# Gated linear attention by levels: diagonal and level 0 in level 1's products, half-width query streams, no carry into level 6

## The diff under test

The diagonal and level 0 no longer have products of their own size. Raw queries are stored with the odd ones last in each group of four; the even queries meet the raw keys in a product of 16 columns (level 0's slot), and the odd raw queries go with level 1's queries into one product of 32 columns, whose keys are level 1's. Levels 2 to 4 stream 16 columns, those of the second halves. All five results lie in one PSUM bank. The span product of level 1 is formed in place in the odd columns of `alpha`. Level 6 takes what it needs unchanged from level 5's tile, and its carry is dropped. The core of the diff (the new layout of the tiles, the waits of ScalarE's copies and the order of calls on ScalarE are cut):

```diff
-KEEPS = 6
+KEEPS = INNER
+CARRIES = OUTER - 1
...
-    owned = [s == t] + [((s >> (l + 1)) == (t >> (l + 1))) & ((s >> l) % 2 == 0) & ((t >> l) % 2 == 1)
-                        for l in range(INNER)]
+    owned = [(s == t) | ((t % 2 == 1) & (s == t - 1))]
+    owned += [((s >> (l + 1)) == (t >> (l + 1))) & ((s >> l) % 2 == 0) & ((t >> l) % 2 == 1) for l in range(1, INNER)]
...
+        NATURAL = [[4, N // 4], [2, 2], [1, 2]]
+        ODD_LAST = [[4, N // 4], [1, 2], [2, 2]]
...
-        RUNS = ((0, 2), (1, 3, 4), (5, 6))
+        RUNS = ((0, 1), (2, 3, 4), (5, 6))
...
-                nc.scalar.copy(q_raw[:, n % 2], src[:]).then_inc(q_set, 1)
+                nc.scalar.copy(view(states, raw_q(n), ODD_LAST), view(src, 0, NATURAL)).then_inc(q_set, 1)
...
+            def carry_odd_k(n):
...
+                nc.scalar.copy(view(states, tile_k(1) + 1, [[2, N // 2]]),
+                               view(states, raw_k(n) + 1, [[2, N // 2]])).then_inc(carry_set, 1)
...
                 carry(n, 5)
-                carry(n, 6)
...
+            def decay_first(n):
...
+                nc.vector.tensor_tensor(view(states, tile_k(1), [[2, N // 2]]), view(states, raw_k(n), [[2, N // 2]]),
+                                        view(alpha, 1, [[2, N // 2]]), ALU.mult)
+
             def span_products(n):
...
+                m = N // 2
+                odd = view(alpha, 1, [[2, m]])
+                nc.vector.tensor_tensor(odd, view(alpha, 0, [[2, m]]), odd, ALU.mult).then_inc(span_set, 1)
...
+            def q_decayed(n):
+                dve.wait_ge(q_set, n + 1)
+                dve.wait_ge(span_set, INNER * n + 1)
+                nc.vector.tensor_tensor(view(states, tile_q(1), NATURAL), view(states, raw_q(n), ODD_LAST),
+                                        view(alpha, 0, NATURAL), ALU.mult).then_inc(decayed, 1)
...
-                nc.vector.copy_predicated(blocks[:].rearrange("p b t -> p (b t)"), owned[:, mask].bitcast(U32),
-                                          of_bank[:, N_IN * at:N_IN * at + N_IN]).then_inc(kept, 1)
+                if k == 0:
+                    at, order, natural = 0, [[ROW, GB], [1, HALF], [HALF, 2]], [[BLOCK, GB], [2, HALF], [1, 2]]
+                elif k == 1:
+                    at, order, natural = 2 * HALF, [[ROW, GB], [2, 8], [1, 2]], [[BLOCK, GB], [4, 8], [1, 2]]
+                else:
+                    w = 2 ** k
+                    groups = N_IN // (2 * w)
+                    at, order, natural = level_at(k), [[w, groups], [1, w]], [[2 * w, groups], [1, w]]
+                to = 2 ** k if k > 0 else 0
+                nc.vector.copy_predicated(view(blocks, to, natural), view(owned, k * N_IN + to, natural).bitcast(U32),
+                                          view(lo_bank, at, order)).then_inc(kept, 1)
...
                     norm_floor(n - 1)
-                    for k in range(LO_KEPT, KEEPS):
-                        keep(n - 1, k)
...
+                    decay_first(n + 1)
                     span_products(n + 1)
                     q_decayed(n + 1)
                 tail_part(n, "late")
-                for k in range(LO_KEPT):
+                for k in range(KEEPS):
                     keep(n, k)
                 if n + 1 < U:
-                    for l in range(1, INNER):
+                    for l in range(2, INNER):
                         decay(n + 1, l)
...
                 if run == RUNS[0]:
                     pe.wait_ge(q_set, n + 1)
-                    pe.wait_ge(q0_set, n + 1)
                     pe.wait_ge(k_set, n + 1)
-                    positive(pe, kept, KEEPS * (n - 1) + LO_KEPT)
-                    block_products(lo_bank, 0, state0[:, 2 + n % 3], q_raw[:, n % 2])
-                if run == RUNS[1]:
                     positive(pe, kept, KEEPS * n)
+                if run == RUNS[2]:
+                    positive(pe, near_out, n)
                     pe.wait_ge(norm_sq_set, n + 2)
...
-                    if l < INNER:
-                        last = block_products(*((hi_bank, l // 2) if l % 2 else (lo_bank, 1 + l // 2)), k, q)
...
+                    if l == 0:
+                        last = block_products(raw_k(n), raw_q(n), [[4, 8], [1, 2]], 0, ROW, HALF)
+                    elif l == 1:
+                        last = block_products(tile_k(1), raw_q(n) + 2, [[tile_q(1) - raw_q(n), 2], [4, 8], [1, 2]],
+                                              HALF, ROW, BLOCK)
+                    elif l < INNER:
+                        last = block_products(tile_k(l), tile_q(l) + w, [[2 * w, BLOCK // (2 * w)], [1, w]],
+                                              level_at(l), HALF, HALF)
...
+                            for s, of in ((0, l), (BLOCK, l - 1)):
+                                row = s + 2 * BLOCK * m
+                                last = mm(hi_bank[row:row + BLOCK, col:col + w],
+                                          view(states, tile_k(of) + T * b + s, [[1, BLOCK]]),
+                                          view(states, tile_q(l - 1) + T * b + w,
+                                               [[tile_q(l) - tile_q(l - 1) + BLOCK, 2], [1, BLOCK]]),
+                                          start=True, stop=True)
```

More of the change, by code:

```diff
@@ L71, in decoder_kernel @@
         N_IN = GB * BLOCK
-        owned = sb("owned", [P, 1 + INNER, N_IN])
+        owned = sb("owned", [P, INNER, N_IN])
         lanes = sb("lanes", [P, 2])
@@ L90, in decoder_kernel @@
         spans = sb("spans", [P, N])
-        q_raw = sb("q_raw", [P, 2, N])
-        state0 = sb("state0", [P, 5, N])
-        states = sb("states", [P, OUTER, 2, N])
+        RAW_Q, RAW_K = 2 * OUTER, 2 * OUTER + 2
+        states = sb("states", [P, 2 * OUTER + 5, N])
         squares = sb("squares", [P, 2, N])
@@ L134, in decoder_kernel @@
         stage_k, stage_g, stage_q = (
-            states[:, 2 * k:2 * k + 2].rearrange("p l a n -> p (l a n)") for k in range(3))
+            states[:, 4 * k:4 * k + 4].rearrange("p l n -> p (l n)") for k in range(3))
         stage_v = v_sb[:].rearrange("p r b h v -> p (r b h v)")
@@ L141, in decoder_kernel @@
         ring = tuple(bank("ring%d" % k) for k in range(4))
-        AT_NEAR, AT_FAR, AT_NORM = 2 * N_IN, 2 * N_IN + 2 * BLOCK, 2 * N_IN + 6 * BLOCK
+        AT_NEAR, AT_FAR, AT_NORM = 0, 2 * BLOCK, 6 * BLOCK
+        HALF = BLOCK // 2
+        ROW = 3 * HALF
         w_hi, w_split, xT_hi, xT_lo = sem("w_hi"), sem("w_split"), sem("xT_hi"), sem("xT_lo")
@@ L156, in decoder_kernel @@
                              "attnT_set", "oT_set"))
-        q0_set, decayed, span_set, kept, norm_sq_set, v_set, o_set = (
-            sem(n) for n in ("q0_set", "decayed", "span_set", "kept", "norm_sq_set", "v_set", "o_set"))
+        decayed, span_set, kept, norm_sq_set, v_set, o_set = (
+            sem(n) for n in ("decayed", "span_set", "kept", "norm_sq_set", "v_set", "o_set"))
         rk_set, rq_set, ln_stat, ln_var, ln_rstd, ln_out = (
@@ L269, in view, with raw_q, raw_k, tile_q @@
             return bass.AP(whole.tensor, whole.offset + start, [list(whole.ap[0])] + dims)
[L271 to L279, removed]
+        NATURAL = [[4, N // 4], [2, 2], [1, 2]]
+        ODD_LAST = [[4, N // 4], [1, 2], [2, 2]]
+        def raw_q(n):
+            return (RAW_Q + n % 2) * N
+        def raw_k(n):
+            return (RAW_K + n % 3) * N
+        def tile_q(l):
+            return 2 * (l - 1) * N
+        def tile_k(l):
+            return tile_q(l) + N
+        def halves(l, w, decays):
+            q, k = tile_q(l), tile_k(l)
             first, second = (q + w, k) if decays else (q, k + w)
-            return view(tensor, first, [[second - first, 2], [2 * w, N // (2 * w)], [1, w]])
-        RUNS = ((0, 2), (1, 3, 4), (5, 6))
+            return view(states, first, [[second - first, 2], [2 * w, N // (2 * w)], [1, w]])
+        RUNS = ((0, 1), (2, 3, 4), (5, 6))
         DONE = {l: j + 1 for j, l in enumerate(l for run in RUNS for l in run)}
-        LO_KEPT = 4
+        def level_at(l):
+            return GB * ROW + (l - 2) * GB * HALF
         def span_at(l):
-            return 0 if l < 2 else 2 * (N // 2 - N // 2 ** l)
+            return 2 * (N // 4 - N // 2 ** l)
         N_W, N_C = 16 * 4, 16 * 2
@@ L418, in alpha_out @@
                 act.wait_ge(g_mm, n + 1)
-                positive(act, q0_set, n)
-                positive(act, decayed, OUTER * (n - 1) + 1)
+                positive(act, decayed, OUTER * (n - 1) + 2 if n > 0 else 0)
                 nc.scalar.activation(alpha[:], ring_of(("g", n))[:], ACT.Sigmoid).then_inc(alpha_set, 1)
@@ L424, in q_out @@
                 act.wait_ge(q_mm, n + 1)
-                positive(act, level_mm, LEVELS * (n - 2) + 1)
-                positive(act, q0_set, n - 1)
+                positive(act, level_mm, LEVELS * (n - 2) + DONE[1])
+                positive(act, decayed, OUTER * (n - 2) + 1)
                 src = ring_of(("q", n))
-                nc.scalar.copy(q_raw[:, n % 2], src[:]).then_inc(q_set, 1)
```

(110 more changed lines are left out.)

## What the kernel has to compute

```python
q = _l2norm((x @ Wq).reshape(Bb, Tt, H, DK))
k = _l2norm((x @ Wk).reshape(Bb, Tt, H, DK))
v = (x @ Wv).reshape(Bb, Tt, H, DV)
alpha = jax.nn.sigmoid(x @ Wg).reshape(Bb, Tt, H, DK)

def step(S, qkva):
    q_t, k_t, v_t, a_t = qkva
    S = a_t[..., None] * S + k_t[..., None] * v_t[:, :, None, :]
    o_t = jnp.einsum('bhkv,bhk->bhv', S, q_t)
    return (S, o_t)
...
x = x + _L0_attn_ref(_layernorm(x, axis=-1), L0_attn_Wq, L0_attn_Wk, L0_attn_Wv, L0_attn_Wg, L0_attn_Wo)
x = x + _L0_xattn_ref(_layernorm(x, axis=-1), ctx_1024, L0_xattn_W)   # softmax cross-attention
x = x + _L0_ffn_ref(_layernorm(x, axis=-1), L0_ffn_gate_w, L0_ffn_down_w, ...)   # two of eight experts
```

## The kernel as it stood

| | |
|---|---|
| time, median of 3 runs | 528.22 us (526.36 to 531.09) |
| span of the profiled execution | 526.4 us |
| the three times | 526.36, 531.09, 528.22 us; the span of the profiled execution stands beside the lowest of them |
| TensorE matmul / weight load busy | 481.6 us (91%) / 397.2 us (75%) |
| VectorE busy | 382.8 us (73%), 1090 instructions |
| ScalarE busy | 356.7 us (68%), 829 instructions |
| GpSimd busy | 96.8 us (18%) |
| mean granted TensorE clock | 0.974 |

### Its profile

How to read it: one execution, slowest core, us unless ns; L and a number is a source line. 1 busy time by engine, 2 the same in 40 slices (tenths; PEclk the granted TensorE clock), 3 DMA queues, 4 the chain that set the end, 5 groups by cost and what they waited for, 6 DMA issues and landing times. The chain is left out here.

```text
span 526.4 us, 26012 instructions
## 1 busy us (share of the span) xinstructions
PE 481.6 (91%) x11236; PEld 397.2 (75%) x11236; DVE 382.8 (73%) x1090; ACT 356.7 (68%) x829; POOL 96.8 (18%) x102
## 2 busy tenths in 40 slices
PE   1899999999998899999998899999998999988645
PEld 1687878877887688878887788888887887867534
DVE  5778886766678697784878697785778597773772
ACT  4867777767776857788666877768666867756221
POOL 1112211111112021231111121142012121130120
PEclk9989999999999999999998999999999999989958
DMA  8900000001010010022110010022100010020112
GB/s 321 303 4 4 2 4 4 4 4 42 4 44 2 2 44 4 4 65 62 43 29 18 4 42 4 4 63 63 42 5 3 3 44 4 4 82 3 40 40 80
DMA packets 15264, 20.35 MB, mean 39 GB/s; under 512 B 1200, under 2 KB 12976, under 8 KB 15152
## 3 DMA queue, kind: packets, MB, share of 16 engines
q1 hardware_dynamic: 13872, 14.49, 8.4%
q0 software_dynamic: 1280, 4.20, 2.9%
HBM read 16.60 MB, written 2.10 MB: 36 GB/s over the span
## 5 line engine op out<-in xcount | busy, mean ns | idle before, releaser
L456 ACT COPY states<-states 128x512 f32<-128x512 f32 (+1 forms) x160 | 94.6, 591 | 91.6 <-DVE states L682 85.1
L682 DVE TENSOR_TENSOR states<-states,spans 128x512 f32<-128x512 f32 x128 | 88.4, 690 | 15.0 <-ACT states L456 4.1
L369 POOL TENSOR_TENSOR rnorm<-norm_sq,neg_half 128x4 f32<-128x4 f32 x32 | 33.0, 1032 | 291.1 <-DVE norm_sq L725 291.1
L1194 PE MATMUL acc<-wo_sb,oT_sb 128*128 128x256 f32 x256 | 60.9, 381 | 0.7 <-ACT oT_sb L483 0.7
L1096 PE MATMUL ring<-xnT,wk_sb 128*128 128x512 f32 x192 | 53.7, 415 | 2.0 <-DVE xnT L788 1.6
L1109 PE MATMUL ring<-wv_sb,xnT 128*128 128x256 f32 x384 | 55.0, 292 | 0.2 <-DVE wv_sb L925 0.2
L1096 PE MATMUL ring<-xnT,wq_sb 128*128 128x512 f32 x192 | 53.3, 413 | 0.0
L1096 PE MATMUL ring<-xnT,wg_sb 128*128 128x512 f32 x192 | 52.2, 409 | 0.3 <-DVE wg_sb L925 0.3
L713 DVE COPY_PREDICATED blocks<-owned,lo_bank 128x128 f32<-128x128 uint32 x128 | 38.5, 301 | 18.9 <-PE lo_bank L1119 14.9
L1194 PEld LDWEIGHTS acc<-wo_sb,oT_sb 128*128 128x128 f32 x256 | 46.4, 192 | 5.9 <-ACT oT_sb L483 0.9
L1109 PEld LDWEIGHTS ring<-wv_sb,xnT 128*128 128x128 f32 x384 | 48.4, 190 | 0.8 <-DVE wv_sb L925 0.3
(11 more groups left out here) (160 smaller groups left out, 875.9 us busy)
## 6 DMA issues: line engine op xcount, KB each, us to landing
x_buf<-x_dram SPq DMA_DIRECT2D x4, 512.0 KB, 4.1
ctxT_sb<-ctxT_dram SPq DMA_DIRECT2D x8, 256.0 KB, 4.0
ctx_sb<-ctx_dram SPq DMA_DIRECT2D x4, 512.0 KB, 4.6
out_dram<-x_mid SPq DMA_DIRECT2D x6, 256.0 KB, 2.3
states<-wk_dram SPq DMA_DIRECT2D x1, 1024.0 KB, 5.9
states<-wg_dram SPq DMA_DIRECT2D x1, 1024.0 KB, 8.0
states<-wq_dram SPq DMA_DIRECT2D x1, 1024.0 KB, 10.0
v_sb<-wv_dram SPq DMA_DIRECT2D x1, 1024.0 KB, 12.1
```

The lines of the kernel that those rows point to most:

```text
L369: nc.gpsimd.tensor_tensor(rnorm[:, m % 4, GB:2 * GB], norm_sq[:, GB:2 * GB], neg_half[:, GB:2 * GB], ALU.pow).then_inc(rk_set, 1)
L456: nc.scalar.copy(dst, src).then_inc(carry_set, 1)
L682: nc.vector.tensor_tensor(dst, src, by, ALU.mult).then_inc(decayed, 1)
L1194: last = mm(accs[z][:, D * m:D * m + D], oT_sb[:, n % 2, T * b:T * b + T], wo_sb[:, h], start=(h == 0 and m == 0), stop=(h == H - 1 and m ...
```

## A guess before measuring

TensorE, busy for 481.6 of 526.4 us, was taken as the bound. From 528.2 us, 9.8 us for the missing product and 2 us for the transposes' waits were subtracted, giving 516.4 us, range 508 to 523 us.

## On the chip

Change in run time: -2.8%.

The changed kernel takes 513.0 us (median; 512.21 to 516.85) against 528.23 us: 15.2 us less, a ratio of 0.9715 (95% interval 0.9676 to 0.9755). The profiled execution's span went from 526.4 to 510.4 us.

What follows compares the result with a forecast made beforehand.

Steps and rivals of the forecast that it cites:

- The missing product on TensorE: In each of 32 head passes, one of six block products (32 matmul records) goes: 0.305 us a pass, 9.8 us.
- Narrower streams at nothing: In TensorE's block products, streaming fewer columns saves nothing, since records cost their issue and their weights.
- They are not the bound, so nearly all of this stays off the path: VectorE and ScalarE lose decay, keep and carry work, but nearly none of that shortens the time.
- The size of VectorE's relief: On VectorE, one decay of 690 ns and one keep of 301 ns were to go.
- 2 us from the transposes' waits: TensorE's transposes wait 9.4 us for VectorE's normalized rows without the longest wait; an estimated 2 us of it goes.
- The strongest way to the other side: Paired or two-tile queries feed TensorE 5 ns slower per block record: 25.6 us added, 542 us; over 1% slower: 0.04.

## Afterwards

### Why the prediction held, and which step of it failed

The forecast was 516.4 us and the time is 513.0 us, inside the range of 508 to 523 us. The gain was put at 11.8 us and is 15.2 us. That the sum came so near is in part luck: one of the two causes was counted for more than it gives, and the other was taken to be nearly nothing.

- **The missing product on TensorE** was priced at 0.305 us a pass, 9.8 us in all. A product added again costs 0.31 us a pass in the level products, so the price of the records was right. What it is worth to the kernel depends on VectorE: added back to the changed kernel it cost 6.8 us (519.8 us), and taken alone out of the old kernel it gave 0.5 us (528.8 us against 529.3 us beside it). In the second case TensorE's clock hides a part: at a like granted clock of 0.971 to 0.977 the medians are 525.6 and 529.6 us, so an estimate of its worth there is 4 us, which the other executions, at 0.961 to 0.966, lost again.
- **Narrower streams at nothing**: nearly so. With the streams widened again the kernel took 515.0 us, and the level products 0.04 us more a pass. In the trace of the kernel before, 64 records of one column take 0.68 us and 64 of 32 columns 0.61 us. The Trainium skill, "TensorEngine Tiling (Array Packing)", section "Performance Considerations", says that a matmul with a free dimension of 1 has the same latency as one of 60; by that rule the halved streams give nothing, and the trace agrees to within 0.04 us a pass.
- **"They are not the bound, so nearly all of this stays off the path"**, of VectorE and ScalarE, is the step that failed, for VectorE. Its stretch from the keeps (the masked copies that pick out the blocks) to the scaled outputs was 4.26 us long in the median pass and is 3.58 us after, because level 1's decay, a multiply of 0.69 us, has left it. With 0.98 us put back there and TensorE's work untouched, the stretch was 4.33 us and the changed kernel took 523.2 us, 10.2 us more. With the stretch cut to 3.41 us in the old kernel that lacked one product, and ScalarE's work as before, the time fell from 528.8 to 514.7 us. The old kernel was balanced: with the product alone taken out, TensorE's pauses grew from 11.7 to 15.5 us, at the transposes of normalized rows and at projections whose bank VectorE had not yet emptied.
- **The size of VectorE's relief** was also read too large: one decay of 690 ns and one keep of 301 ns were counted as gone, 0.99 us a pass, but VectorE lost 16.9 us of busy time, 0.53 us a pass, as level 1's keys have an instruction of 0.43 us of their own at the start of the pass. Where the work went counts for more here, as the next point shows.
- **Place, not load.** Two masked copies and a ScalarE copy, put back at the start of each pass, changed nothing: 513.2 us. They are 0.58 us of VectorE's time a pass, less than the 0.98 us in the stretch; the same load at both places was not run. Busy shares of 73% and 68% said nothing of this; the stretch's length did.
- **2 us from the transposes' waits**: not there. Without the long one at the start they were 9.4 us and are 9.3 us, although TensorE now reaches them earlier; that they didn't grow is the gain. In the old kernel with the product alone removed they are 20.1 - 9.4 = 10.7 us.

So the main cause of the 15.2 us is VectorE's stretch, shorter by 0.68 us in the median pass, together with one product of 32 records less on TensorE: the shorter stretch lets TensorE run ahead, and the product's 0.31 us a pass pay only with it in full. All of the change but the product gave 8.4 us (528.2 to 519.8 us), and the product on top of it 6.8 us. The product alone gave 0.5 us, so the two depend on each other. How the 8.4 us divide between the shorter stretch and the rest of the new order was not run by itself: with the stretch made long again the changed kernel was still 5 us faster than the old one without the product (523.2 and 528.8 us; 4 us by the ratios of 0.9902 and 0.9976), and the cause of that stays open.

The strongest way to the other side, queries in pairs or from two tiles that feed TensorE 5 ns a record more slowly, did not come, and no run shows such a price: the 64 records that read pairs, half of them from two tiles, take 0.68 us, 10.6 ns each, and 64 contiguous ones with the same neighbours, in the old kernel without one product, 0.69 us.

### What to carry to other kernels

When one engine is busy for 91% and others for some 70%, take the chain that another engine runs between two of its meetings with the first, and compare its length before and after: here 0.7 to 1 us of VectorE's time there was worth 10 us and more over 32 passes. A saving on the busiest engine pays only as far as that chain keeps up, and the rest turns into waits. Look for them in the busiest engine's own pauses: 11.7 us before, 15.5 us with the product alone gone, 10.0 us once the stretch was shortened too. Work put back at two places of the same pass (513.2 us with 0.58 us at its start, 523.2 us with 0.98 us in the stretch) tells place from load at the cost of two runs; give both the same size.

### What was not expected of the hardware

TensorE's clock added to the cost of the waits. In the old kernel with one product removed, TensorE waited 2.00 us for rows at 175 us; then its granted clock fell to half. Its timeline and its windows there (busy us of each engine, then the granted clock, the DMA share and GB/s):

```profile
175.38 1.09 PE L1203 MATMUL ring<-ident,xn 128*128 128x128 f32 x8 [2.00 <-DVE xn L664]
176.31 1.45 PE L1175 MATMUL ring<-v_sb,attnT 128*128 128x128 f32 x8
177.56 3.21 PE L1194 MATMUL acc<-wo_sb,oT_sb 128*128 128x256 f32 x8
```

```profile
174.00:176.00 2.00, 0.62 (x6) 0.62 (x7) 1.93 (x8) 1.95 (x4) 0.00 (x0) 1.00 0.00 0
176.00:178.00 2.00, 2.00 (x15) 1.91 (x14) 1.80 (x4) 0.78 (x2) 0.00 (x0) 0.70 0.03 8
178.00:180.00 2.00, 2.00 (x6) 1.64 (x5) 1.60 (x3) 1.89 (x4) 0.00 (x0) 0.50 0.00 0
180.00:182.00 2.00, 2.00 (x100) 1.56 (x100) 1.64 (x4) 0.66 (x3) 0.00 (x0) 0.94 0.00 0
```

A granted clock of 0.50 is the 1.2 GHz level. The eight records of the output projection took 3.21 us here and 1.89 us elsewhere. Half of the time at the half level, summed from 14 to 455 us of the trace, is 5.1 us in this run and in the one with 0.98 us of load in VectorE's stretch, 3.4 us in the kernel before and 1.7 us in the changed one; this is an estimate of what the clock took. Not every such wait was followed by a fall: the kernel before waited 2.00 us at the same point of the program, at 179 us, and kept full speed. The clock also held the half level for 13.7 to 20.5 us on end in the last 27 us of all of these runs, 17.1 us in the kernel before and 20.5 us in the changed one, so that the 0.8 us saved behind the last value projection are not put down to the change.
